# Two-layer graph network: four checks of adjT moved behind layer one, totals between passes, altered rows through DRAM

**Trace summary.** The page is one execution under the profiler, slowest core; times in us unless marked ns, Lnnn a source line. Parts: engine busy times, 40 slices in busy tenths (PEclk is TensorE's granted clock), DMA queues, the critical chain, the costliest instruction groups (busy, mean ns, idle before and its releaser), DMA issues.

```text
span 183.0 us, 2646 instructions
## 1 busy us (share of the span) xinstructions
PE 170.9 (93%) x915; PEld 85.9 (47%) x915; DVE 120.3 (66%) x317; ACT 98.7 (54%) x160; POOL 56.6 (31%) x67
## 2 busy tenths in 40 slices
PE   7959999999999979999999899999999999999960
PEld 2224444444544423459455444795455444444450
DVE  1489997769759999880910858313678514789681
ACT  4799999996936579994000511103412143568731
POOL 4910000002552538850478207000000007537500
PEclk9999999999999999998599999999999999999997
DMA  5999998924999438308401104500000000114333
GB/s 166 306 410 410 403 329 257 338 57 104 316 381 343 163 136 245 108 5 288 175 1 1 1 0 142 188 0 0 0 0 4 0 0 0 63 57 174 115 116 100
DMA packets 13109, 26.98 MB, mean 147 GB/s; under 512 B 3948, under 2 KB 4409, under 8 KB 13092
## 3 DMA queue, kind: packets, MB, share of 16 engines
q1 hardware_dynamic: 12452, 25.27, 40.1%
q0 software_dynamic: 640, 1.50, 3.6%
HBM read 21.15 MB, written 5.61 MB: 146 GB/s over the span
## 4 chain that ended last, share of the span: by engine, by line
PE 54%; DVE 17%; DMA 12%; ACT 10%; issue 3%; SPq 2%; DVEq 0%; ACTq 0%
PE f_psum L1551 21%; PE f_psum L1677 14%; DMA f_stage<-in_adjT 7%; DMA zrows<-f_z 6%; ACT f_square L997 4%; ACT f_square L996 4%; PE f_psum L1645 4%; DVE f_st L1258 3%; PE f_psum L1495 3%; PE f_psum L1584 3%; DVE f_z L1284 3%; DVE f_scratch L1224 2%; PE f_psum L1577 2%; DVE f_x_agg L1310 2%; PE f_psum L1704 1%
## 5 line engine op out<-in xcount | busy, mean ns | idle before, releaser
L1551 PE MATMUL f_psum<-f_a,f_x 128*128 128x512 f16 (+3 forms) x264 | 58.2, 367 | 0.0
L1495 PE MATMUL f_psum<-f_x_agg,f_a 128*128 128x512 f16 (+3 forms) x242 | 53.9, 383 | 2.7 <-DVE f_a L1198 2.7
L1495 PEld LDWEIGHTS f_psum<-f_x_agg,f_a 128*128 128x128 f16 (+3 forms) x242 | 23.8, 100 | 32.2 <-DVE f_a L1198 4.1
L1551 PEld LDWEIGHTS f_psum<-f_a,f_x 128*128 128x128 f16 (+1 forms) x264 | 26.0, 101 | 25.3 <-issue 3.1
L969 POOL TENSOR_TENSOR f_x<-f_x,f_scratch 128x512 f32<-128x512 f32 (+1 forms) x11 | 13.9, 1269 | 45.0 <-ACT f_scratch L1107 45.0
L1677 PE MATMUL f_psum<-f_w,f_x_agg 128*128 128x512 f16 x120 | 27.5, 379 | 0.0
L920 POOL TENSOR_TENSOR f_x<-f_x 128x512 f16<-128x512 f32 (+1 forms) x11 | 12.7, 1158 | 47.7 <-ACT f_x L1021 47.7
L1054 ACT ACTIVATE f_x_agg<-f_psum 128x512 f16<-128x512 f32 (+1 forms) x12 | 6.0, 552 | 26.2 <-PE f_psum L1551 26.2
L1677 PEld LDWEIGHTS f_psum<-f_w,f_x_agg 128*128 128x128 f16 x120 | 11.7, 98 | 13.8
L996 ACT ACTIVATE f_square<-f_stage,f_half 128x1354 f32<-128x1354 f32 (+1 forms) x11 | 15.7, 1425 | 1.5 <-DMA f_stage<-in_adjT 0.7
L997 ACT ACTIVATE f_square<-f_square,f_quarter 128x1354 f32<-128x1354 f32 (+1 forms) x11 | 15.7, 1426 | 0.4
(11 more groups left out here) (239 smaller groups left out, 199.4 us busy)
## 6 DMA issues: line engine op xcount, KB each, us to landing
f_stage<-in_adjT SPq DMA_DIRECT2D x9, 677.0 KB, 6.2
zrows<-f_z SPq DMA_DIRECT2D x10, 257.5 KB, 3.8
f_x<-in_x SPq DMA_DIRECT2D x10, 256.0 KB, 6.2
out<-f_stage SPq DMA_DIRECT2D x10, 256.0 KB, 2.0
f_scratch<-low_bits SPq DMA_DIRECT2D x4, 625.0 KB, 7.1
f_stage<-low_bits SPq DMA_DIRECT2D x4, 625.0 KB, 7.4
f_shared<-in_wT SPq DMA_DIRECT2D x1, 1024.0 KB, 5.9
f_stage<-in_wqT SPq DMA_DIRECT2D x1, 1024.0 KB, 5.4
```

The source lines that it names most:

```text
L1495: last = mm(psum[0:m, L0_BANK[i], :], a16[0:r, k, i * P:i * P + m], x16[0:r, h, k, :], start=(k == 0 and h == 0), stop=(k == KT - 1 and h ...
L1551: last = mm(psum[:, A_BANK[n % 6], 0:w], x216[0:r, h, k, t * P:(t + 1) * P], a16[0:r, k, c0:c0 + w], start=(k == 0 and h == 0), stop=(k == ...
```

**Timings so far.**

| what | value |
|---|---|
| median of 3 runs | 184.55 us |
| profiled execution, its own time | 184.76 us |
| its span | 183.0 us |
| mean granted TensorE clock | 0.976 |
| TensorE busy | 170.9 us (93%) |
| VectorE busy | 120.3 us (66%) |
| ScalarE busy | 98.7 us (54%) |
| GpSimd busy | 56.6 us (31%) |
| DMA | 26.98 MB, mean 147 GB/s |

**Task.**

```python
q = (x[sub] @ Wq.T + bq).reshape(-1, HEADS, DK)
k = (x[obj] @ Wk.T + bk).reshape(-1, HEADS, DK)
att = ((q * k).sum(-1) / sqrt(DK)).T
scores = zeros((HEADS, n, n)).at[:, sub, obj].set(att)
scores = where(adj == 0, -inf, scores)
scores = scores.at[:, di, di].set(1e-07)
F = softmax(scores, axis=2).sum(axis=0) / HEADS
x = layernorm(x + F @ x)
x = layernorm(x + relu((adj @ x) @ W.T + b))
```

**Modification.**

- Tiles 0, 1, 9 and 10 of adjT are no longer checked as they come; they are read from DRAM a second time into the space of x16 after layer one, and checked then. The first part of tile 1 is loaded ahead of its rest. ScalarE makes the high halves of x for tiles 0 to 5.
- The low bits of the pair numbers are made by four integer operations of VectorE, not eight of GpSimd. The degree sums run inside row tile 6.
- Pairs are taken in 25 pieces of 400 (were 20 of 500), in 100 rows of 100 (were 125 of 80). The column sums of piece j-2 stand ahead of the product of piece j, between half passes; the last two pieces' sums follow them.
- `difference`, its copies and its PSUM banks are gone. A DRAM buffer `fixes` is filled with zeros, `delta` is written to it by an indexed DMA, and its 11 tiles are read back and added to x2 by GpSimd. One more W tile runs ahead of the first correction.

```diff
-UC = 500
+FP, FC = 100, 100
+UC = 400
-CLOSE_UP = (3, 5)
-FILTER_AT = [7 + (6 * j) // 5 for j in range(UN)]
-SUMS_AT = 31
-AT = [5, 9, 12, 27, 29, 33, 47, 55]
+CLOSE_UP = (3, 5, 7)
+FILTER_AT = [20 + (3 * j) // 2 for j in range(UN)]
+SUMS_AT = 59
+AT = [14, 18, 21, 36, 38, 42, 55, 62]
+REREAD = [0, 1, 10, 9]
+CHECKED = [2, 3, 4, 5, 6, 7, 8]
+ACT_HIGH = range(6)
+DEGREES = 5
...
+            sp.wait_ge(l0_ps, KT)
+            for n, k in enumerate(REREAD):
+                if n >= 2:
+                    sp.wait_ge(adj_checked, len(CHECKED) + n - 1)
+                for r0, r1 in pieces(k):
+                    sp.dma_start(again[n % 2][r0:r1, :], adjT[k * P + r0:k * P + r1, :]).then_inc(adj_in[k % STAGES], 16)
...
+            sp.dma_start(fixes[0:KT * P, :].rearrange("(p t) (h n) -> p (t h) n", p=P, n=D // 2),
+                         across[:, :, :].rearrange("p t s -> p (t s)")[:, None, 0:D // 2]
+                         .to_broadcast([P, 2 * KT, D // 2])).then_inc(fixes_zero, 16)
+            sp.wait_ge(fixes_out, 16)
+            for i in range(KT):
+                done, _ = r_in(i)
+                for r0, r1 in pieces(i):
+                    sp.dma_start(r_sb[i][r0:r1, :], fixes[i * P + r0:i * P + r1, :]).then_inc(done, 16)
...
+            pool.wait_ge(target_ok, 1)
+            pool.wait_ge(fixes_zero, 16)
+            pool.wait_ge(delta_ok, 1)
+            g.indirect_dma_start(fixes, bass.IndirectOffsetOnAxis(target_i[0:HALF, 0:1], 0),
+                                 delta[0:HALF, :], None).then_inc(fixes_out, 16)
...
-            for k in range(KT):
-                check_adj(k)
+            for k in range(1, 4):
+                high_x(k)
+            for n, k in enumerate(CHECKED):
+                act.wait_ge(adj_in[k % STAGES], adj_count(k))
+                check_adj(k, adj32[k % STAGES], n)
+                if 4 <= k + 2 < ACT_HIGH.stop:
+                    high_x(k + 2)
...
-                if j >= 2:
-                    pe.wait_ge(hit_ok, j - 1)
+                if j >= 2:
+                    union(j - 2)
                 mm(psum[:, 2 + j % 2, 0:UC], hash16, one_obj[:, j * UC:(j + 1) * UC],
                    start=True, stop=True).then_inc(hit_ps, 1)
...
-            def union(first, end):
-
-                pe.wait_ge(hit_ok, end * EP // UC)
-                for c in range(first, end):
-                    last = mm(psum[0:EP, 2, c:c + 1], one_obj[:, c * EP:(c + 1) * EP], ones1[:, 0:1], start=True, stop=True)
+            def union(j):
+
+                pe.wait_ge(hit_ok, j + 1)
+                for q in range(UC // FP):
+                    e0, column = j * UC + q * FP, UC + j // 2 * (UC // FP) + q
+                    last = mm(psum[0:FP, 2 + j % 2, column:column + 1], one_obj[:, e0:e0 + FP], ones1[:, 0:1],
+                              start=True, stop=True)
                 return last
...
-            def difference(i):
-
-                if i < KT:
-                    m = krows(i)
-                    if i >= 2:
-                        pe.wait_ge(r_copied, i - 1)
-                    mm(psum[0:m, R_BANK[i], :], oh16[:, i * P:i * P + m], d16, start=True, stop=True).then_inc(r_ps, 1)
...
-            pe.wait_ge(d16_ok, 1)
-            pe.wait_ge(oh_ok, 1)
-            difference(0)
             out_tile(2)
+            out_tile(3)
```

More of the change, by code:

```diff
@@ L57 @@
 MAGIC = 1.5 * 2.0 ** 23
-UC = 500
+FP, FC = 100, 100
+assert FP * FC == E
+UC = 400
 UN = E // UC
-OC = 2500
+OBJECTS = [(0, 2400), (2400, 4800), (4800, 7200), (7200, E)]
+CHUNK = [sum(j * UC >= e1 for _, e1 in OBJECTS) for j in range(UN)]
 WARM = 9
 CATCH_UP = 6
-CLOSE_UP = (3, 5)
-FILTER_AT = [7 + (6 * j) // 5 for j in range(UN)]
-SUMS_AT = 31
-AT = [5, 9, 12, 27, 29, 33, 47, 55]
+CLOSE_UP = (3, 5, 7)
+FILTER_AT = [20 + (3 * j) // 2 for j in range(UN)]
+SUMS_AT = 59
+AT = [14, 18, 21, 36, 38, 42, 55, 62]
 ZB = 4
@@ L559, in fast_path @@
         agg16 = x_agg[:, 0:DT * N].bitcast(F16).rearrange("p (h t n) -> p h t n", h=2, t=DT)
+        again = [x_agg[:, KT * D // 2 + k * N:KT * D // 2 + (k + 1) * N] for k in range(2)]
         sub_low = stage[:, 0:E // 2].bitcast(F16)
@@ L600, in fast_path @@
         diag_sb = sb("diag_sb", [2, N // 2])
[L602 to L623, removed]
+        pair_i = sb("pair_i", [FP, 2 * FC], I32)
+        pair_f = sb("pair_f", [FP, 2, FC])
+        tmp_e = sb("tmp_e", [FP, 2, FC])
+        valid = sb("valid", [FP, FC])
+        key = sb("key", [FP, FC])
+        mask_i = sb("mask_i", [FP, FC], I32)
+        cand = sb("cand", [FP, FC])
+        shift_i, union_i = cand[:, :].bitcast(I32), valid[:, :].bitcast(I32)
+        half_e = sb("half_e", [FP, FC])
+        key8 = sb("key8", [FP, CAND])
+        used8 = sb("used8", [FP, CAND])
+        so8 = sb("so8", [FP, 2, CAND])
+        look_i = sb("look_i", [FP, CAND], I32)
+        looked = sb("looked", [FP, CAND])
+        vals = sb("vals", [FP, CAND, 3], F16)
+        active = sb("active", [FP, CAND])
+        upto = sb("upto", [FP, CAND])
+        zero_e = sb("zero_e", [FP, CAND])
+        total16 = sb("total16", [FP, 1], F16)
+        pos = sb("pos", [FP, CAND])
+        pos16 = sb("pos16", [FP, CAND], F16)
         slot = sb("slot", [P, 3])
@@ L676, in fast_path @@
         xoc = scratch[0:HALF, 2560:2560 + D]
-        d16 = at(scratch, 3072, D // 2).bitcast(F16)
         v16 = at(scratch, 3328, D // 2).bitcast(F16)
-        r_sb = at(scratch, 3584, 3, D)
+        r_sb = ([scratch[:, n * D:(n + 1) * D] for n in range(6)]
+                + [scratch[:, 3584 + n * D:3584 + (n + 1) * D] for n in range(4)] + [xsxo[:, 0:D]])
         delta = tx[:, 0, :]
-        hi_tmp = tx[:, 1, :].bitcast(F16).rearrange("p (a n) -> p a n", n=D)
+        hi_tmp = tx[:, 1, 0:D // 2].bitcast(F16)
         dT16 = square[:, 512:1024].bitcast(F16).rearrange("p (h t n) -> p h t n", h=2, n=P)
         y = at(stage, 0, 3, D)
-        pc_i = scratch[0:EC, 0:2 * EP].bitcast(I32)
-        pc_f, pc_hi = scratch[0:EC, 256:256 + 2 * EP], scratch[0:EC, 512:512 + 2 * EP]
-        pc_low = scratch[0:EC, 768:768 + EP].bitcast(F16)
+        pc_i = scratch[0:FC, 0:2 * FP].bitcast(I32)
+        pc_t = scratch[0:FC, 256:256 + 2 * FP].bitcast(I32)
+        pc_low = scratch[0:FC, 768:768 + FP].bitcast(F16)
         c32 = sb("c32", [P, C32])
@@ L696, in fast_path @@
         iota16, ones16 = c16[:, 0:N], c16[:, N:N + P]
[L697 to L701, removed]
+        tri = c16[0:FP, N + P:N + P + FP]
+        cap = c16[0:FP, N + P + FP:N + P + FP + HALF]
+        twice16 = c16[0:HALF, N + P + FP + HALF:N + 2 * P + FP + HALF]
+        last16 = c16[0:1, N + 2 * P + FP + HALF:C16]
         pairs_in = sem("pairs_in")
@@ L706, in fast_path @@
         adj_in = [sem(f"adj_in{s}") for s in range(STAGES)]
-        adj_first_in = [sem(f"adj_first_in{n}") for n in range(2)]
+        adj_first_in = [sem(f"adj_first_in{n}") for n in range(3)]
         w_in = sem("w_in")
@@ L715, in fast_path @@
         low_out = sem("low_out")
-        low_in = [sem(f"low_in{n}") for n in range(E // OC)]
+        low_in = [sem(f"low_in{n}") for n in range(len(OBJECTS))]
         pool_chain = sem("pool_chain")
@@ L815, in fast_path, with r_in, adj_total @@
         Y_BANK = [A_BANK[i % 6] for i in range(KT)]
-        R_BANK = [2 + i % 2 for i in range(KT)]
         PARTS = [(0, D // 2), (D // 2, D)]
         PART_BANK = [A_BANK[(KT - 1 + n) % 6] for n in range(2)]
+        def r_in(i):
+            if i < XIN:
+                return x_in[i], x_count(max(range(i, KT, XIN)))
+            if i < XIN + STAGES:
+                return adj_in[i - XIN], adj_total(i - XIN)
+            return adj_first_in[i - XIN - STAGES], 16
+        def adj_total(n):
+            return arrived(range(n, KT, STAGES)) + arrived(k for k in REREAD if k % STAGES == n)
         def x_count(k):
@@ L826, in adj_count, with again_count, rows_of_x @@
             return arrived(range(k % STAGES, k + 1, STAGES))
+        def again_count(n):
+            slot = REREAD[n] % STAGES
+            return arrived(range(slot, KT, STAGES)) + arrived(k for k in REREAD[:n + 1] if k % STAGES == slot)
         @block.sync
         def _(sp):
-            sp.dma_start(pc_i, pairs_c).then_inc(pairs_c_in, 16)
-            for k in range(KT):
+            def rows_of_x(k):
                 for r0, r1 in pieces(k):
                     sp.dma_start(x32[r0:r1, k, :], x[k * P + r0:k * P + r1, :]).then_inc(x_in[k % XIN], 16)
-                if k >= STAGES:
[L835 to L845, removed]
-                if k == STAGES:
-                    sp.wait_ge(low_ok, 1)
-                    sp.dma_start(low_bits.rearrange("t (c p) -> c t p", p=EP),
-                                 pc_low.rearrange("c (t p) -> c t p", p=EP)).then_inc(low_out, 16)
@@ new lines, in tile @@
+            def tile(k, c0, c1, done):
+                for r0, r1 in pieces(k):
+                    sp.dma_start(adj32[k % STAGES][r0:r1, c0:c1], adjT[k * P + r0:k * P + r1, c0:c1]).then_inc(done, 16)
+            rows_of_x(0)
```

(165 more changed lines are left out.)

114 lines of the change are left out of this document (54 added, 60 removed).

**Forecast.** TensorE was taken to bound the kernel nearly everywhere, busy 170.9 of 183.0 us. The terms summed as 184.5 - 2.5 - 3 - 0.9 + 1.2 - 2.4 + 1 = 177.9 us; predicted 177.8 us, range 174.5 to 181.3.

**After the run.** The kernel now needs 5.9% more time.

The changed kernel takes 196.39 us (median of 4, 194.67 to 197.68) beside 185.51 us (183.88 to 188.57): ratio 1.0586, 95% interval 1.0412 to 1.0761, so it is slower by 5.9%. Medians are of all executions, while ratios and intervals are of the fast ones alone, whose medians here are 195.36 and 184.55 us. The profiled execution has a span of 195.9 us (183.0 before), 197.68 us in its own time, the longest of the four, so its stages add up to some 2 us more than the medians differ by.

A forecast was written before the change was run, and what follows sets the result against it.

The forecast's parts named there:

- The other terms of the sum: All terms but the checks: 2.5, 3, 0.9 and 2.4 us less, 1.2 and 1 us more.
- The late checks on ScalarE: Four adjT checks behind layer one, where ScalarE idles some 26 us before the first block is drained: should cost nothing.
- Loading: TensorE waits 2.7 us for VectorE's cast; four checks gone and tile 1's first part early give 2.5 us back.
- The clock behind the column sums: Clock lost around the 80 sums is 3.4 us; woven between passes they leave no long run, 3 us back.
- The wait of 0.9 us for the hits: TensorE's wait before the products that find pairs: goes too, 0.9 us less.
- The extra sums: 100 column sums for 80, at 0.06 us each: 1.2 us more.
- The one-hot products: Last stage: 11 products at 0.21 us each fall away, 2.4 us less; the way through DRAM runs beside TensorE.
- The wait for delta: Small edge products stand later in the blocks, so delta's transposition may wait about 1 us, an estimate.
- the strongest one to no gain: Last stage: x2's first fixed tile 6 us behind the first correction and the clock falling again, about 185 us.

**Why the prediction was wrong.**

The forecast was 177.8 us (174.5 to 181.3), a gain of 3.6%, and the kernel became 5.9% slower, 196.39 us beside 185.51. The main cause is the four checks of adjT behind layer one, which were forecast to cost nothing: with them and their reads left out the kernel took 186.81 us, 9.6 us less. The other terms of the sum, a gain of 6.6 us taken together, did not come either, as that kernel is still no faster than the one before (ratio 1.0072).

**The late checks on ScalarE: the step that failed most.** The argument was that ScalarE idles some 26 us before the first block of layer two is drained, so four checks put there cost nothing. Two things in it were wrong. The 26 us are four waits of ScalarE for blocks, taken together over all of layer two; before the first drain it was idle 15.8 us. From the kernel before, the waits (total us, times, longest):

```profile
ACT f_x_agg L1054 <- PE f_psum L1551: 26.2, 4, 15.8
```

and the timeline:

```profile
100.36 2.74 ACT L1054 ACTIVATE f_x_agg<-f_psum 128x512 f16<-128x512 f32 x6 [15.83 <-PE f_psum L1551]
```

And that idle time lay behind ScalarE's other work, 8.3 us for the squares of x and 5.5 us for W and the rest, while the change puts two of the checks ahead of that work. ScalarE worked through its instructions in order: it stood idle 7.5 us (76.94 to 84.48) until the second read landed, with work ready behind the wait. The four checks then took about 12 us, and the drains of layer two began at 110.39 instead of 100.36. TensorE ended its sixth block at 106.9, waited 4.9 us for a free bank, and then ran at a granted clock of 0.50 and 0.64 for 6.2 us, 2.7 us more. With the same reads and checks put behind the squares of x and W and nothing else altered, the kernel took 188.49 us, 7.9 us less; beside the 9.6 us that leaving them out gives. So most of the cost was the place of a wait in a queue, not the work. The Trainium skill, in "Trainium Architecture — The Big Picture", section "Inside one NeuronCore", says that each engine has its own instruction stream and meets the others only at semaphores; the trace agrees, the 7.5 us standing in front of 8 us of work whose input was long there.

**Loading: forecast 2.5 us less, measured 2.8 us more at layer one's end.** Fewer checks did not start the loads earlier. The last load of adjT went out at 28.93 (28.53 before), since ScalarE was given the high halves of x too, waited for x tile 3 until 12.46 and began its first check at 12.99; before, it began one at 6.88. Five checks from 12.99 end where seven from 6.88 did. With the halves put back on VectorE the kernel took 193.77 us, 2.6 us less, a difference inside the noise of the two medians; but layer two started at 60.76 to 62.16 in the three profiled executions that had them there, and at 63.09 to 67.54 in the four that had them on ScalarE, whose loading is the same program (so of the 2.8 us a part can be scatter). At 61.55 (62.17 before) 0.6 us is gained where 2.5 were forecast: the first load that has to wait for a stage buffer, now that tile 0's last part is loaded and cast later, goes out at 12.30, and at 9.94 before.

**The clock behind the column sums: forecast 3 us back, measured none.** The idea that sums between passes would not lower the clock was right: with the halves of x back on VectorE TensorE stood idle only 1.41 us before the first product that finds pairs (the first hit), with that product put five passes later still, in another run, it did not stop there at all, and in both the granted clock stayed at 1.00 through the woven sums. What was missed is that TensorE would stop there. z, which VectorE makes of each row tile of layer one, ended at 71.3, not 65.3. It began later, at 43.55 and not 38.63, since loading ended later and the degree sums, from which z's factors come, moved into row tile 6. That is not all of it: with both undone and the checks last, z began at 37.79 and still ended at 66.4, 1.2 us later than before, its fifth tile waiting 2.57 us for the store of an earlier one to DRAM. The low bits of the pair numbers, now made after the loading, are loaded shortly ahead of these stores (at 38.94, and at 30.48 before). That these loads hold the stores up is read from the traces; no run moves them alone. TensorE idled 2.05 us, and the clock was 0.64 and 0.55 over the next 8.5 us, 3.4 us lost, just what the run of 80 sums had lost before. The Trainium skill, in "TensorE: Matmul & The Clock Gate", section "Part 1: The HAM clock gate (the "warmup" mystery)", says that the clock is set by how busy TensorE has been; the trace agrees, with the two near-halved stretches behind stops of 2.05 and 4.9 us.

**The wait of 0.9 us for the hits: forecast gone, measured 2.05 and 1.10 us,** for the same late z and then for VectorE's work on the first hit.

**The extra sums: forecast 1.2 us more.** Four sums take 0.17 us between passes at full clock (80.47 to 80.64), 0.043 us each, so at that clock 100 take 4.3 us where 80 in one run took 4.9. The term had the wrong sign.

**The one-hot products: forecast 2.4 us less, measured 0.4.** With them put back the kernel took 196.30 us, beside 196.39, and its last stage, from the first W product to the end, was 44.4 us long, beside 43.9 (43.3 before the change). The timeline of the changed kernel there, of TensorE and GpSimd:

```profile
155.62 0.66 PE L1764 MATMUL f_psum<-f_c,f_tx 128*128 128x128 f32 x4 [0.87 <-DVE f_tx L1495]
...
161.70 12.29 POOL L1017 TENSOR_TENSOR f_x<-f_x,f_scratch 128x512 f32<-128x512 f32 x10 [4.38 <-DMA f_scratch<-fixes]
...
167.11 0.38 PE L1789 MATMUL f_psum<-f_scratch,f_ac 128*128 128x512 f16 x1
```

And the chain of waits through VectorE near its end (start, us):

```profile
177.79 0.69 DVE f_z L1543
178.51 0.70 DVE f_st L1335
179.63 0.69 DVE f_z L1543
180.34 0.70 DVE f_st L1335
181.47 0.69 DVE f_z L1543
```

The first correction stands 15.1 us after the first W product (11.7 before), because one more W tile runs ahead of it and delta is 0.87 us late. From the fourth tile on VectorE's z and statistics set the pace, 1.84 us a tile, whatever TensorE saves. The wait for delta had been put at about 1 us, and that held. The path named as the strongest one to no gain was x2's first fixed tile coming 6 us too late through DRAM, with the clock falling again, 185 us in all. The tile was not late, as GpSimd began its first add at 161.70, 5.8 us before VectorE's first z of the stage (167.52). The clock did fall again, but behind stops that this path did not have in it.

In short, terms of TensorE's row were added up, while the queues of ScalarE and VectorE that feed it had been reordered. What stays open is why three mends together (checks last, halves of x on VectorE, degree sums ahead of row tile 6), 187.66 us, gave only 0.8 us more than the checks alone when timed (ratios 1.0139 and 1.0143), though their profiled execution was at 184.55; it shows ScalarE's last check reaching TensorE's path again, with 1.39 us of waiting, and no single cause for the rest.

**What to carry to other kernels.**

Idle time of an engine is a place in its queue: before work is put there, look at what stands behind it in program order and when its input lands, and put what waits for a DMA behind what is ready. When two engines feed the one that bounds, a saving for the third is worth something only if their own chains end no later; list the first and last instruction of each chain that moves. Where the granted clock falls behind a stop of TensorE, add what it costs to the stop itself: 4.9 us of waiting came to 7.6 here. And read a total of waits by its longest one: the 26 us were four waits, and only 15.8 us of them stood where the work was to go.

**What the hardware showed that was not expected.**

A stop of about 2 us can halve the clock, and one of 1.4 us need not: behind stops of 2.05 and 3.24 us the granted clock was 0.50 to 0.64 for 6 to 8.5 us, behind 1.39 and 1.41 us it stayed at 1.00. At the lower level 28 matmuls took 9.12 us where 6.22 was the time at the higher. In the kernel before, 80 one-column sums stood in one run, with TensorE busy all through, and the clock behind them was 0.50 and 0.73; in groups of four between passes, without a long stop before them, it stayed at 1.00.

Filling 2.8 MB of DRAM from a small block of zeros took 15.4 us to land, at 351 GB/s of all traffic in the stretch from 96.0 to 106.9; nothing waited for it here.
